# The first pass's output added into HBM by DMAs, with a new order of the first stage and of the last unit

## What was changed

The x rows of the first pass are copied from `x` to `out` by eight DMAs of SyncE during the first pass. Finals 0 to 7 then hold only silu and the product with s; GpSimd issues a DMA for each that adds the tile to `out` in HBM. Their s tiles have four places instead of two, and the fifth to eighth load waits for the adding DMA of the tile four before. In the first stage the weights `wiT` are loaded one quarter at a time, each behind an x tile; the first products take three tiles and a quarter of the columns at a time; `woT` is loaded after the last tile but one is normalized; v uses six PSUM banks instead of four; the attention tables are made later. In the last unit GpSimd adds ScalarE's copies into `g_sb` first and VectorE adds the PSUM banks on top, in place; finals 8 and 9 both precede that unit's sums, and three of the last stores go in halves.

```diff
-                                     (_k + 2, "G"), (_k + 3, "G"), (_k + 4, "V"), (_k + 4, "G")]):
-    FINALS.append((0, 2 * (_f // 4) + _f % 2 + 4 * (_f % 4 // 2), AT["D", 0, NQ - 1, _f // 4], _after, _who))
+for _f, (_after, _who, _send) in enumerate([(_k, "V", _k + 1), (_k, "V", _k + 1), (_k + 1, "V", _k + 2),
+                                            (_k + 1, "G", _k + 1), (_k + 2, "G", _k + 2), (_k + 3, "G", _k + 3),
+                                            (_k + 4, "G", _k + 4), (_k + 4, "V", _k + 4)]):
+    FINALS.append((0, 2 * (_f // 4) + _f % 2 + 4 * (_f % 4 // 2), AT["D", 0, NQ - 1, _f // 4], _after, _who, _send))
...
+FB = [0, 1, 0, 1, 0, 1, 2, 3, 4, 5, 0, 1, 2, 3, 4, 5]
+
+
+
+V_ORDER = [("T", 0), ("T", 1), ("V", 0, 0, 0), ("T", 2), ("V", 1, 0, 0), ("V", 2, 0, 0)]
+V_ORDER += [("V", _i, 0, 1) for _i in range(3)] + [("V", _i, 1, 0) for _i in range(3)]
+V_ORDER += [("T", 3), ("V", 3, 0, None)] + [("V", _i, 1, 1) for _i in range(3)]
+V_ORDER += [("T", 4), ("V", 3, 1, None), ("T", 5)]
 for _i in range(4, NT):
     V_ORDER.append(("V", _i, 0, None))
     if _i + 2 < NT:
         V_ORDER.append(("T", _i + 2))
     V_ORDER.append(("V", _i, 1, None))
...
+    g.dma_start(m.wiT[:, 0, :, :], m.wi_h[0]).then_inc(m.s_wi[0], 16)
...
-    for iq in range(4):
-        g.dma_start(m.wiT[:, iq, :, :], m.wi_h[iq]).then_inc(m.s_wi[iq], 16)
...
-    g.wait_ge(m.s_xn, 10)
+
+    for iq in range(1, 4):
+        g.wait_ge(m.s_x[iq - 1], 16)
+        g.dma_start(m.wiT[:, iq, :, :], m.wi_h[iq]).then_inc(m.s_wi[iq], 16)
+    g.wait_ge(m.s_xn, NT - 1)
     g.dma_start(m.woT[:, :, :], m.wo_h[:, :, :]).then_inc(m.s_wo, 16)
...
+    def final_product(f):
+
+        t = FINALS[f][1]
+        g.wait_ge(m.s_fl[m.place(f)], m.landed(f))
         for dh in range(2):
             cols = slice(512 * dh, 512 * (dh + 1))
             y = m.g_sb[:, t, cols]
-            if who == "G":
-                g.wait_ge(m.s_fs, 2 * f + dh + 1)
-                g.tensor_tensor(y, y, m.sf(f)[:, cols], op=ALU.mult).then_inc(m.s_fx[1], 1)
-                g.wait_ge(m.s_fx[1], 2 * sum(u[4] == "G" for u in FINALS[:f]) + dh + 1)
-            else:
-                g.wait_ge(m.s_fv, N_FV[f] - 1 + dh)
+            g.wait_ge(m.s_fs, 2 * f + dh + 1)
+            g.tensor_tensor(y, y, m.sf(f)[:, cols], op=ALU.mult).then_inc(m.s_fg, 1)
...
+    def send(f):
+
+        ps, t, _, _, who, _ = FINALS[f]
+        r0 = 1024 * ps + 128 * t
+        if f == 0:
+            g.wait_ge(m.s_pre, 16 * 8)
+        if who == "G":
+            g.wait_ge(m.s_fg, N_FG[f])
+        else:
+            g.wait_ge(m.s_fv, N_FV[f])
+        g.dma_start(m.out_h[r0:r0 + 128, :], m.g_sb[:, t, :], accum_op=ALU.add).then_inc(m.s_out[f % 4], 16)
...
-                    g.wait_ge(m.s_c, 6 * k + 2 * i + x + 1)
+                    if k == LAST:
+                        g.wait_ge(m.s_sn, 6 * k + 2 * i + x + 1)
+                    else:
+                        g.wait_ge(m.s_c, 6 * k + 2 * i + x + 1)
...
+        for f, t in enumerate(FINALS):
+            if t[3] == k and t[4] == "G":
+                final_product(f)
+            elif t[3] == k and t[4] == "VG":
+                final_sum(f)
+            if t[5] == k:
+                send(f)
...
+    for t in range(8):
+        s.wait_ge(m.s_pr, 14 * (20 + 4 * t))
+        s.dma_start(m.out_h[128 * t:128 * (t + 1), :],
+                    m.x_h[HALO + 128 * t:HALO + 128 * (t + 1), :]).then_inc(m.s_pre, 16)
...
+    for f in range(16):
+        r0 = 1024 * FINALS[f][0] + 128 * FINALS[f][1]
+        if 4 <= f < F1:
+            s.wait_ge(m.s_out[f - 4], 16)
+        elif f == F1:
+            for b in range(4):
+                s.wait_ge(m.s_out[b], 32)
+        elif f >= F1 + 2:
+            s.wait_ge(m.s_pr, 14 * (AT["U", NP - 1, NQ - 1, min(f - F1 - 2, GPC - 1)] + 1))
+        s.dma_start(m.sf(f), m.s_h[r0:r0 + 128, :]).then_inc(m.s_fl[m.place(f)], 16)
+        if f >= F1:
+            s.dma_start(m.xf(f), m.x_h[HALO + r0:HALO + r0 + 128, :]).then_inc(m.s_fl[m.place(f)], 16)
...
+    def store(f, halves):
+        ps, t, _, _, who, _ = FINALS[f]
+        r0 = 1024 * ps + 128 * t
+        for i in range(halves):
+            cols = slice(D // halves * i, D // halves * (i + 1))
+            if "G" in who:
+                s.wait_ge(m.s_fg, N_FG[f] - (halves - 1 - i))
+            else:
+                s.wait_ge(m.s_fv, N_FV[f] - (halves - 1 - i))
+            s.dma_start(m.out_h[r0:r0 + 128, cols], m.g_sb[:, t, cols]).then_inc(m.s_out[4], 16)
+
+    for f, halves in ((8, 1), (9, 1), (10, 1), (11, 1), (13, 1), (12, 2), (14, 2), (15, 2)):
+        store(f, halves)
...
+    a.wait_ge(m.s_const, 3)
+    a.activation(m.ptmp[:, 0:1], m.eps_c[:, 0:1], AF.Sqrt)
...
+        if k == LAST:
+
+            a.wait_ge(m.s_af, N_AF[k])
+            final_silu(F1, 0)
+            final_silu(F1, 1)
...
         if k == LAST:
             final_sums(F1)
+            final_sums(F1 + 1)
+        if unit == ("U", NP - 1, NQ - 1, GPC - 1):
+            wd_sums(chunk(unit), 1)
...
+                if k < LAST:
+                    t = m.tmp[:, 2 * i + x, :]
+                    v.wait_ge(m.s_sn, 6 * k + 2 * i + x + 1)
+                else:
+                    th, dh = C_BLOCKS[i]
+                    t = m.g_sb[:, 4 * th + 2 * unit[3] + x, 512 * dh:512 * (dh + 1)]
+                    v.wait_ge(m.s_pl, N_PL[k] + 2 * i + x + 1)
                 v.wait_ge(m.s_pr, 14 * k + 7 + 2 * i + x)
...
-    p.wait_ge(m.s_pt, 3 * NS)
...
+        if b < NS:
+            p.wait_ge(m.s_pt, 3 * (b + 1))
...
-    p.wait_ge(m.s_se, NM)
...
-                elif i == 1 and k:
+                elif i == 1 and k == 0:
+                    p.wait_ge(m.s_se, NM)
+                elif i == 1:
                     p.wait_ge(m.s_c, 6 * (k - 1) + 5 + x)
...
+            if f < F1:
+                return fin[:, D * (f % 4):D * (f % 4) + D]
+            if f in (8, 9, 14, 15):
+                o = 2048 * {8: 0, 9: 1, 14: 2, 15: 3}[f] + D * xs01
+                return fin[:, o:o + D]
```

More of the change, by code:

```diff
@@ L46 @@
             ("a", S1, T1, False), ("c", A22, T4, False), ("a", S4, B22, False)]
+C_BLOCKS = ((0, 0), (1, 1), (1, 0))
 GPC = 4
@@ L76 @@
 _k = AT["D", 0, NQ - 1, 1]
-for _f, (_after, _who) in enumerate([(_k, "V"), (_k, "V"), (_k + 1, "V"), (_k + 1, "G"),
-                                     (_k + 2, "G"), (_k + 3, "G"), (_k + 4, "V"), (_k + 4, "G")]):
-    FINALS.append((0, 2 * (_f // 4) + _f % 2 + 4 * (_f % 4 // 2), AT["D", 0, NQ - 1, _f // 4], _after, _who))
+for _f, (_after, _who, _send) in enumerate([(_k, "V", _k + 1), (_k, "V", _k + 1), (_k + 1, "V", _k + 2),
+                                            (_k + 1, "G", _k + 1), (_k + 2, "G", _k + 2), (_k + 3, "G", _k + 3),
+                                            (_k + 4, "G", _k + 4), (_k + 4, "V", _k + 4)]):
+    FINALS.append((0, 2 * (_f // 4) + _f % 2 + 4 * (_f % 4 // 2), AT["D", 0, NQ - 1, _f // 4], _after, _who, _send))
 _k = AT["D", NP - 1, NQ - 1, 1]
 for _f, _who in enumerate(["VG", "VG", "VG", "VG", "VG", "VP", "VP", "VP"]):
-    FINALS.append((1, 2 * (_f // 4) + _f % 2 + 4 * (_f % 4 // 2), AT["D", 1, NQ - 1, _f // 4], _k, _who))
+    FINALS.append((1, 2 * (_f // 4) + _f % 2 + 4 * (_f % 4 // 2), AT["D", 1, NQ - 1, _f // 4], _k, _who, None))
 F1 = 8
-STORED = [0, 1, 2, 3, 4, 5, 6, 7, 8, 9, 10, 13, 11, 14, 12, 15]
 N_FV = [2 * sum("V" in t[4] for t in FINALS[:_f + 1]) for _f in range(16)]
 N_FG = [2 * sum("G" in t[4] for t in FINALS[:_f + 1]) for _f in range(16)]
-V_ORDER = [("T", 0), ("T", 1), ("V", 0, 0, 0), ("T", 2), ("V", 1, 0, 0), ("T", 3), ("V", 2, 0, 0), ("V", 3, 0, 0)]
-V_ORDER += [("V", _i, 0, 1) for _i in range(4)] + [("T", 4)] + [("V", _i, 1, None) for _i in range(4)]
-V_ORDER += [("T", 5)]
+FB = [0, 1, 0, 1, 0, 1, 2, 3, 4, 5, 0, 1, 2, 3, 4, 5]
[3 more added lines that the diff above has]
+V_ORDER += [("T", 4), ("V", 3, 1, None), ("T", 5)]
 for _i in range(4, NT):
@@ L98 @@
     V_ORDER.append(("V", _i, 1, None))
+V_BANK, V_FREE = {}, {}
+_last = [_t[1:3] for _t in V_ORDER if _t[0] == "V" and _t[3] != 0]
+for _t in V_ORDER:
+    if _t[0] == "V" and _t[1:3] not in V_BANK:
+        _n = len(V_BANK)
+        V_FREE[_t[1:3]] = _last.index(list(V_BANK)[_n - 6]) + 1 if _n >= 6 else 0
+        V_BANK[_t[1:3]] = _n % 6
 class Mem:
@@ L166, in final_sums, with final_sum @@
             y = m.g_sb[:, t, cols]
-            if who == "G":
-                g.wait_ge(m.s_fs, 2 * f + dh + 1)
-                g.tensor_tensor(y, y, m.sf(f)[:, cols], op=ALU.mult).then_inc(m.s_fx[1], 1)
-                g.wait_ge(m.s_fx[1], 2 * sum(u[4] == "G" for u in FINALS[:f]) + dh + 1)
-            else:
-                g.wait_ge(m.s_fv, N_FV[f] - 1 + dh)
+            g.wait_ge(m.s_fs, 2 * f + dh + 1)
[10 more added lines that the diff above has]
+        g.dma_start(m.out_h[r0:r0 + 128, :], m.g_sb[:, t, :], accum_op=ALU.add).then_inc(m.s_out[f % 4], 16)
+    def final_sum(f):
+        t = FINALS[f][1]
+        g.wait_ge(m.s_fl[m.place(f)], m.landed(f))
```

(123 more changed lines are left out.)

19 lines of the change are left out of this document (1 added, 18 removed).

## The program it belongs to

```python
x = values                                   # (2, 8192, 1024) f32
xn = layernorm(x)                            # over the last axis
v = (xn @ Wi.T) split into 8 heads of 128
s = gaussian_attention(v) @ Wo.T             # fixed weights exp(-0.5*((k-q-off)/std)**2)/(std*sqrt(2*pi))
acc = 0
for wg, wu, wd in experts:                   # 8 experts, (1024,4096), (1024,4096), (4096,1024)
    acc += (silu(xn @ wg) * (xn @ wu)) @ wd
return x + s * silu(acc)
```

## Where the time went without the edit

| | value |
|---|---|
| time, 3 runs | 4926.1, 4924.95, 4919.29 us |
| profiled execution | 4951.25 us, span 4950.2 us (core 2) |
| spans of the 8 cores | 4931.2, 4927.6, 4950.2, 4948.2, 4893.2, 4896.5, 4891.5, 4896.1 us |
| granted clock of the 8 cores | 0.985, 0.987, 0.980, 0.980, 0.996, 0.995, 0.994, 0.995 |
| TensorE / VectorE / ScalarE / GpSimd busy (core 2) | 98% / 67% / 43% / 45% |
| DMA | 455.14 MB, mean 92 GB/s |

### Profiler output for the unedited kernel

The page is one execution under the profiler, slowest core; times in us unless marked ns, Lnnn a source line. Parts: engine busy times, 40 slices in busy tenths (PEclk is TensorE's granted clock), DMA queues, the critical chain, the costliest instruction groups (busy, mean ns, idle before and its releaser), DMA issues.

```text
span 4950.2 us, 82185 instructions; the slowest of 8 cores (4891.5 to 4950.2 us)
## 1 busy us (share of the span) xinstructions
PE 4860.0 (98%) x22218; PEld 2196.9 (44%) x22416; DVE 3317.3 (67%) x5272; ACT 2105.2 (43%) x3480; POOL 2222.1 (45%) x2088
## 2 busy tenths in 40 slices
PE   7999999999999999999989999999999999999998
PEld 4444444444444444444433444444444444444443
DVE  3367667766766766776666667667667766766765
ACT  4344444444444444444433344444444444444443
POOL 0144444444444445444443444454444444445444
PEclk8899999999999999999988999999999999999998
DMA  5555555654655555455465445545444544554553
GB/s 132 124 80 92 90 86 81 94 89 78 99 86 81 90 90 88 80 94 89 78 145 123 79 77 99 90 78 94 88 86 84 94 86 78 99 89 79 92 90 107
DMA packets 86686, 455.14 MB, mean 92 GB/s; under 512 B 9584, under 2 KB 9584, under 8 KB 53360
## 3 DMA queue, kind: packets, MB, share of 16 engines
q0 software_dynamic: 74448, 406.88, 49.6%
q1 hardware_dynamic: 11808, 43.00, 2.5%
HBM read 839.91 MB, written 16.78 MB: 173 GB/s over the span
## 4 chain that ended last, share of the span: by engine, by line
PE 95%; DVE 2%; issue 1%; DMA 1%; POOL 0%; ACT 0%; SPq 0%; DVEq 0%; POOLq 0%; ACTq 0%
PE psum L622 92%; PE psum L538 1%; PE psum L570 1%; DMA xnT<-x 1%; DMA gu_sb<-x 0%; DVE tmp L462 0%; PE psum L556 0%; POOL h_sb L188 0%; PE psum L523 0%; DVE wd_sb L423 0%; DVE gu_sb L407 0%; DVE gu_sb L409 0%; DVE gu_sb L410 0%; DVE h_sb L483 0%; PE psum L541 0%
## 5 line engine op out<-in xcount | busy, mean ns | idle before, releaser
L462 DVE TENSOR_TENSOR tmp<-tmp,psum 128x512 f32<-128x512 f32 x2304 | 1525.2, 685 | 1029.6 <-PE psum L622 1018.6
L341 ACT ACTIVATE tmp<-psum 128x512 f32<-128x512 f32 x2304 | 1374.6, 597 | 1621.4 <-PE psum L622 1612.8
L622 PE MATMUL psum<-xnT,gu_sb 128*128 128x512 f16 x8192 | 1908.4, 381 | 1.4 <-ACT h_sb L308 1.4
L188 POOL TENSOR_TENSOR h_sb<-tmp 128x512 bf16<-128x512 f32 x768 | 969.4, 1272 | 1846.6 <-ACT tmp L350 1048.7
L622 PE MATMUL psum<-wd_sb,h_sb 128*128 128x512 bf16 x6976 | 1554.2, 382 | 14.7 <-DVE h_sb L480 2.6
L622 PE MATMUL psum<-x_sums,gu_sb 128*128 128x512 f16 x6144 | 1467.1, 382 | 30.4 <-DVE tmp L462 21.3
L622 PEld LDWEIGHTS psum<-xnT,gu_sb 128*128 128x128 bf16 x8192 | 805.1, 98 | 980.1 <-issue 50.1
L206 POOL TENSOR_TENSOR g_sb<-g_sb,tmp 128x512 f32<-128x512 f32 x744 | 919.3, 1267 | 606.7 <-DVE tmp L462 606.7
L622 PEld LDWEIGHTS psum<-wd_sb,h_sb 128*128 128x128 bf16 x7168 | 705.3, 98 | 863.9 <-issue 60.4
L622 PEld LDWEIGHTS psum<-x_sums,gu_sb 128*128 128x128 bf16 x6144 | 599.7, 98 | 781.7 <-issue 101.8
L350 ACT ACTIVATE tmp<-tmp 128x512 f32<-128x512 f32 x768 | 483.9, 630 | 967.5 <-DVE tmp L462 967.5
(11 more groups left out here) (71 smaller groups left out, 1050.8 us busy)
## 6 DMA issues: line engine op xcount, KB each, us to landing
gu_sb<-wgu POOLq DMA_DIRECT2D x256, 1024.0 KB, 10.3
wd_sb<-wd POOLq DMA_DIRECT2D x256, 512.0 KB, 11.9
gu_sb<-x SPq DMA_DIRECT2D x22, 512.0 KB, 5.3
s_spill<-h_sb SPq DMA_DIRECT2D x16, 512.0 KB, 2.6
out<-g_sb SPq DMA_DIRECT2D x16, 512.0 KB, 3.7
xnT<-s_spill SPq DMA_DIRECT2D x12, 512.0 KB, 7.9
xnT<-x SPq DMA_DIRECT2D x12, 512.0 KB, 8.8
wd_sb<-wiT POOLq DMA_DIRECT2D x4, 512.0 KB, 18.5
```

The costliest lines, as they stand in the source:

```text
L188: g.tensor_tensor(m.H(blk, n), m.tmp[:, tg, :], m.tmp[:, tu, :], op=ALU.mult).then_inc(m.s_pl, 1)
L341: a.activation(m.tmp[:, 2 * i + x, :], bank(k, x), AF.Copy).then_inc(m.s_sn, 1)
L462: v.tensor_tensor(t, t, bank(k, x), op=ALU.add).then_inc(m.s_c, 1)
L622: inst = p.matmul(out, lhs, rhs, start=(start and kt == 0), stop=(kt == 3), skip_group_check=True)
```

## Timing with the edit

Faster: a run takes 1.1% less time than it did.

The kernel after takes 4868.06 and 4867.26 us. In the same comparison the kernel before takes 4919.29 to 4926.1 us over four executions, 4922.8 us in the mean. The ratio is 0.9888, 95% interval 0.9864 to 0.9912: about 55 us or 1.1% faster (4922.8 less 4867.7). The forecast was 4890.0 us.

The account below looks back on a forecast made before the run. TensorE, busy for 98% of the span, was taken to bound the kernel. Gains of 22 (turn waits) + 6 (clock after the turn) + 4 (start) + 3 (tail) = 35 us gave 4890.0 us, range 4866.0 to 4914.0.

Parts of the forecast that it names:

- The sum behind it: Whole kernel: 22 + 6 + 4 + 3 = 35 us gained, to 4890.0 us.
- The turn: Between the two passes: TensorE's waits of 31.6 us shrink to 8 to 10 us, a gain of about 22 us.
- 8 to 10 us of waits would remain: Between the passes: the fifth tile still needs the first's product added in DRAM and s loaded behind it; 8 to 10 us.
- The clock after the turn: After the turn core 2 stands at 0.81 for 100 us, some 19 us lost; a shorter stall returns 6 us.
- The first stage: At the start TensorE waits 14.0 us for the first normalized tiles; products in order of landing gain 4 us.
- The tail: At the end: one more tile before the last unit, and GpSimd's sums before TensorE ends, gain about 3 us.
- The slow side: Slow adding DMAs delay weight loads; the fifth tile holds GpSimd over 23.87 us; about 4950 us; slower had chance 0.07.

## Review

### Why the prediction held, and where its terms were wrong

Direction and range held: 4890 us (4866 to 4914) was forecast and 4868 us measured, 2 us inside the range. The sum behind it was 35 us. Against the measured 55 us it is too small, since about 24 us came from a lower clock in the kernel before; against the 29 to 32 us at equal clock it is close, but partly by luck: the waits of the turn were taken 12 us too high and the first stage 8 us too low.

**The main cause.** The program is 29 to 32 us faster at equal clock: 4868.4 us beside 4897.5 us of the kernel before on one occasion. Measured one part at a time beside 4899.5 us, the new turn between the passes with the new tail alone gives 20.2 us (4879.3 us), the new first stage alone 11.8 us (4887.7 us); together 32.0. The whole has 31.5 beside the same 4899.5 us and 29 beside the 4897.5 us measured with it, so the parts add up to within 3 us. The other 24 us or so of the first comparison (4922.8 less 4898.5, the middle of those 4897.5 and 4899.5) are put down to the clock of the first die in the kernel before: in its profile TensorE did the first stage there at 0.81, so that its first unit started at 201.7 us on core 1 and at 175.4 us on core 4 of the other die. The clocks of the four timed executions are not on record; that an execution of this kernel with two cores at 0.989 took 4923.07 us, and nine with all cores at 0.993 or more 4896.8 to 4901.1 us, supports it. The same old first stage, in the run with only the new turn and tail, ran at 0.98 and 1.00 on all eight cores. Which die and which execution get the lower clock is not explained, and that the change could make it rarer was not shown: one execution of the whole change had a die at 0.982 and took 4934.43 us.

**The turn: 22 us of waits were forecast.** The step that failed was that 8 to 10 us of waits would remain. TensorE's waits in the turn fell from 31.1 to 21.0 us on core 4, whose die had no such drop on either side, so 10 us and not 22. The mechanism of what remained was named in the forecast (the fifth s tile needs the adding DMA of the first, in a queue shared with 3 MB of weights), but sized at half: GpSimd waited 16.13 us for the fifth s tile, since the adding DMA it depends on went out behind 3 MB of weights and took 17.6 us, and the s load behind it 13.9 us. With the first two adding DMAs issued ahead of the weights the first took 6.2 us and TensorE's waits fell to 15.6 us, but with the clock at 0.92 in that stretch, so that a gain in time is not shown. With plain stores in their place the kernel took 4865.3 us, 2.4 us less; three of its cores ended 4853.4 to 4856.0 us after the start, with GpSimd's wait down to 3.3 to 4.5 us, so on some cores the adding cost more than the time shows. The Trainium skill (DMA: Bandwidth & Descriptors, SWDGE vs HWDGE vs iDMA) says that a DMA that accumulates can only be issued by GpSimd; no run here issued one from another engine. Sent from GpSimd, among its weight loads, the adding and the plain form landed at medians of 13.5 and 11.0 us on core 4.

**The clock after the turn: 6 us were forecast.** About that much came, as an estimate. The forecast took it from core 2, which stood at 0.81 for 100 us; after the change cores 0 to 3 stood at 1.00 from 2600 to 2700 us. Part of core 2's loss went with its die (cores 4 to 7 stood at 0.97 to 0.99 in that stretch before), but core 4 gained too: from 2450 to 2800 us TensorE loaded weights 77 times more often, worth about 17 us at 463 in 100 us, of which the waits are 10; the other 6 to 7 us are clock that was not lost (0.96 in the mean over these 350 us before, 0.98 after). The waits of 10 us, some 6 us of clock, a wait of 3.0 us near the end that fell to 0.7 us, and 1.3 us of tail add up to about the 20.2 us of the new turn and tail. So each long stall of TensorE in the turn cost its length and some reduced clock behind it.

**The first stage: 4 us were forecast, 11.8 came.** The step that failed was to expect that products in the order of landing shorten the 14.0 us for which TensorE waits for normalized tiles. That wait stayed: 13.2 us before and 15.0 us after on core 4. What fell were the waits for ScalarE's transposed tiles, from 11.5 to 3.5 us, and the wait of 1.4 us for s. The order of products and loads with six banks, but without the rest, made the first unit later by 6 us (182.8 against 176.8 us on one core): TensorE then waited 6.98 us behind ScalarE's tables and 5.48 us for an x tile beside the load of woT, and its clock fell to 0.50 for 4 us behind the first of these stalls. The tables alone, made later, with s waited for inside the first unit, gave 1.8 us of time (4.9 us in the mean over the cores). Order, late tables and late woT together gave 11.8 us; no other combination was run, so the share of woT is not known. The forecast spoke of neither the tables nor woT.

**The tail: 3 us were forecast.** From VectorE's last read of TensorE's result to the end of the span it was 4893.2 - 4875.4 = 17.8 us before and 4863.6 - 4847.1 = 16.5 us after on core 4: 1.3 us. The final sums of VectorE behind TensorE still form the end. A wait of TensorE ahead of its last products with Wd, which the forecast did not name, gave another 2.3 us: 3.0 us before, for VectorE's sums of Wd, and 0.7 us after, where the last U unit makes these sums at its start and not near its end.

**The slow side did not come.** The forecast's case for 4950 us was that the adding DMAs hold up the weight loads and keep GpSimd waiting for more than 23.87 us. GpSimd waited 12.8 to 16.13 us on the eight cores, and no wait of TensorE for gate, up or down weights appears in the list of its waits.

### What to carry to other kernels

Before a gain is booked, look at the clock of every core in every execution of the kernel before: here some 24 of 55 us went with the clock of one die, and measuring each part alone beside fresh runs of before showed it. Count a stall at more than its length: the clock behind it stood at 0.50 to 0.85 here. Look at all cores and not only at the time: without the adding, three cores ended 4 to 10 us earlier and the time moved by 2.4 us. A load that must wait for a DMA inherits all that stands ahead of that DMA in its queue, so count the bytes ahead of it (here 3 MB, 17.6 us) and not only its own 512 KB. When a stage is made to start earlier, look for what it now runs into: the new order cost 6 us by itself and paid only once the tables and a 2 MB load had been moved out of its way.

### What the runs showed of the hardware

The lower clock of a die was 0.81 in the stretches where it stood, with TensorE busy at 80 of 80 us; and all eight cores were also seen at 1.00 for stretches of 1900 us in which TensorE was busy for 1893 to 1898 us. The Trainium skill (TensorE: Matmul & The Clock Gate, Part 1: The HAM clock gate) describes a limiter that takes a whole die to 13/16 of the clock (0.81) once three of its cores run dense matmuls, and holds it while the load lasts. The level agrees; that it comes with every such load does not, and the measurement decides.

After a wait of 11.61 us in the turn of the changed kernel, the granted clock of core 4 was 0.69 and 0.62 in the next windows of 10 us and 1.00 from 2570 us on; after one of 6.98 us in the first stage it was 0.50 for 4 us, which is the level of 1.2 GHz.

An adding DMA of 512 KB from SBUF to HBM took little longer than a plain store in the same queue: medians of 13.5 and 11.0 us to landing on core 4. The two kernels differ by 2.4 us in time and by 4.1 us in the mean over the cores for eight of them, and GpSimd spent a median of 0.88 us on issuing one instead of 0.57 us.
